# Turning half of the gated product in 32 by 32 blocks on VectorE in a routed feed-forward kernel

**Profile.** How to read it: one execution, slowest core, us unless ns; L and a number is a source line. 1 busy time by engine, 2 the same in 40 slices (tenths; PEclk the granted TensorE clock), 3 DMA queues, 4 the chain that set the end, 5 groups by cost and what they waited for, 6 DMA issues and landing times.

```text
span 384.7 us, 4945 instructions
## 1 busy us (share of the span) xinstructions
PE 263.4 (68%) x1074; PEld 171.8 (45%) x1075; DVE 175.6 (46%) x885; ACT 106.9 (28%) x370; POOL 55.0 (14%) x71
## 2 busy tenths in 40 slices
PE   6794000000007796844699999999999999999991
PEld 2583000000006584633446566566566566656661
DVE  3653599999999687438322122122122122112210
ACT  1564000006878416740112122122112212212210
POOL 8000000000000002200300122211122221211111
PEclk9699555555556999855699999999999999999998
DMA  7813999980000000031100115871915501182102
GB/s 184 222 32 100 120 302 294 423 374 8 0 2 0 0 2 1 1 112 61 41 7 9 27 29 181 273 269 20 346 31 201 180 14 26 14 300 68 14 2 26
DMA packets 21391, 41.48 MB, mean 108 GB/s; under 512 B 9225, under 2 KB 16745, under 8 KB 17841
## 3 DMA queue, kind: packets, MB, share of 16 engines
q1 hardware_dynamic: 14558, 35.74, 27.4%
q0 software_dynamic: 3072, 4.20, 6.4%
q10 hardware_dynamic: 3744, 1.36, 2.2%
HBM read 36.38 MB, written 4.91 MB: 107 GB/s over the span
## 4 chain that ended last, share of the span: by engine, by line
PE 36%; DVE 24%; issue 20%; DMA 10%; ACT 4%; POOL 4%; SPq 1%; POOLq 0%; ACTq 0%; DVEq 0%
PE bank L1270 15%; PE bank L1296 6%; DMA out<-big,target 5%; DVE reach L840 5%; DVE cost L777 4%; PE bank L1109 3%; PE bank L1171 3%; POOL out L459 2%; PE bank L1144 2%; DVE below L822 2%; DMA big<-distance_rows 2%; DMA shared<-ctx_t 2%; DVE cost L770 2%; DVE best L771 2%; PE bank L1286 2%
## 5 line engine op out<-in xcount | busy, mean ns | idle before, releaser
L1270 PE MATMUL bank<-weights,big 128*128 x256 | 116.9, 600 | 1.5 <-DVE big L1026 1.0
L1144 PE MATMUL bank<-attn_w,ident 128*128 128x256 f32 x58 | 17.8, 472 | 87.2 <-DVE reach L840 85.3
L1270 PEld LDWEIGHTS bank<-weights,big 128*128 128x128 f32 x256 | 49.2, 193 | 51.2 <-issue 49.7
L1296 PE MATMUL bank<-weights,big 128*128 x256 | 60.7, 380 | 0.7 <-DVE big L1040 0.5
L616 ACT ACTIVATE cost<-bank 128x512 f32<-128x512 f32 x32 | 19.1, 597 | 146.3 <-PE bank L1270 146.3
L1144 PEld LDWEIGHTS bank<-attn_w,ident 128*128 128x128 f32 x58 | 13.7, 242 | 89.9 <-issue 87.5
L1034 DVE TENSOR_TENSOR cost<-cost,bank 128x512 f32<-128x512 f32 x32 | 21.8, 682 | 63.9 <-ACT cost L616 63.9
L1296 PEld LDWEIGHTS bank<-weights,big 128*128 128x128 f32 x256 | 46.1, 190 | 6.2 <-issue 1.3
L1026 DVE TENSOR_SCALAR big<-bank,ln_w 128x128 f32<-128x128 f32 x32 | 11.7, 406 | 69.0 <-PE bank L1259 69.0
L441 POOL DMA_INDIRECT cost<-normed_rows,fetch x16 | 16.4, 1022 | 118.3 <-PE bank L1259 85.6
L459 POOL DMA_INDIRECT out<-big,target x16 | 25.3, 1583 | 55.4 <-DVE big L1040 55.4
(11 more groups left out here) (211 smaller groups left out, 308.0 us busy)
## 6 DMA issues: line engine op xcount, KB each, us to landing
weights<-gate_proj SPq DMA_DIRECT2D x8, 1024.0 KB, 4.9
weights<-up_proj SPq DMA_DIRECT2D x8, 1024.0 KB, 7.7
weights<-down_proj SPq DMA_DIRECT2D x8, 1024.0 KB, 10.0
shared<-ctx_t SPq DMA_DIRECT2D x8, 300.0 KB, 7.5
ctxn<-ctx_n SPq DMA_DIRECT2D x2, 1024.0 KB, 11.5
distance_rows<-turned SPq DMA_DIRECT2D x6, 143.8 KB
ctxn<-ctx_n SPq DMA_DIRECT2D x1, 840.0 KB, 17.3
xs<-x SPq DMA_DIRECT2D x1, 800.0 KB
```

Source lines behind the costliest of these rows:

```text
L1144: nc.tensor.matmul(bank[3][:, 0:256], ident[:, :], attn_w[:, 0, :], start=True, stop=True)
L1270: last = nc.tensor.matmul(bank[2 * k + q][:, :], tT[:, p, c, :], wflat[:, bass.ds(at + nc_o, 512)], start=(c == 0), stop=(c == HC - 1))
L1296: last = nc.tensor.matmul(bank[6][:, 0:H], hidT[:, q, f, :], wflat[:, bass.ds(at + o, H)], start=(q == 0 and f == 0), stop=(q == 1 and f = ...
```

**Timings so far.**

- measured times: 386.59 us median of 3 (386.26 to 386.97)
- profiled execution, its own time: 386.44 us
- its span in the profile: 384.7 us
- TensorE matmuls busy: 263.4 us, 68% of the span
- VectorE busy: 175.6 us, 46%
- ScalarE busy: 106.9 us, 28%
- expert tiles, by the number of scaled results (L1040): 16
- TensorE transposes of the product (L1286): 128 instructions, 19.2 us busy
- ScalarE copies of them (L622): 32 instructions, 594 ns each
- gate and up matmuls (L1270): 256 records, first at 190.4 us, last at 369.0 us

**Computes.**

```python
def _L0_ffn_ref(x, ln1_g, ln1_b, attn_w, ln2_g, ln2_b, gate_w, gate_proj, up_proj, down_proj):
    h = x + jnp.einsum('bsh,oh->bso', _layer_norm(x, ln1_g, ln1_b), attn_w)
    t = _layer_norm(h, ln2_g, ln2_b).reshape(-1, H)
    top_vals, top_idx = jax.lax.top_k(jnp.einsum('th,eh->te', t, gate_w), TOP_K)
    rw = jax.nn.softmax(top_vals, axis=-1)
    ...
    for e in range(NUM_EXPERTS):
        g = jnp.einsum('th,ih->ti', t, gate_proj[e])
        u = jnp.einsum('th,ih->ti', t, up_proj[e])
        oe = jnp.einsum('ti,hi->th', jax.nn.silu(g) * u, down_proj[e])
        out = out + comb[:, e:e + 1] * oe
    return h + out.reshape(B, S, H)
```

**Modification.** The first half of each tile's product (q = 0) is turned by 16 VectorE transposes. Each takes 32 partitions with four separate blocks of 32 columns, one for each group of 128 columns, and writes straight to SBUF. The second half stays with four TensorE transposes and a ScalarE copy. The first half's `turn_hidden` and `copy_hidden` leave the programs of TensorE and ScalarE; on VectorE the block transposes follow the first half's multiplication, and wait until the down product of the tile before has read the buffer.

```diff
@@ -615,12 +615,12 @@
                     act.wait_ge(s_hid, n - 1)
                 nc.scalar.activation(act_g[:, q, :], bank[q][:, :], ACT.Silu).then_inc(s_silu, 1)
 
-            def copy_hidden(n, q):
-                act.wait_ge(s_ht, n + 1)
-                if not isinstance(n, int) or n >= 2:
-                    act.wait_ge(s_down, n)
-                nc.scalar.activation(hidT[:, q, :, :], bank[4 + q][:, :].rearrange("p (f j) -> p f j", f=4),
-                                     ACT.Copy).then_inc(s_htc, 1)
+            def copy_hidden(t):
+                act.wait_ge(s_ht, t + 1)
+                if not isinstance(t, int) or t >= 1:
+                    act.wait_ge(s_down, 2 * t + 1)
+                nc.scalar.activation(hidT[:, 1, :, :], bank[5][:, :].rearrange("p (f j) -> p f j", f=4),
+                                     ACT.Copy).then_inc(s_htc[1], 1)
 
             act.wait_ge(s_table, 1)
             used = act.value_load(ends_i[0:1, NE - 1:NE], min_val=NE, max_val=NT)
@@ -628,23 +628,20 @@
             def tile(t, p):
                 with act.If(t < used):
                     silu(2 * t + 1, 1)
-                    copy_hidden(2 * t, 0)
                     with act.If(t + 1 < used):
                         silu(2 * t + 2, 0)
-                    copy_hidden(2 * t + 1, 1)
+                    copy_hidden(t)
 
             silu(0, 0)
             silu(1, 1)
-            copy_hidden(0, 0)
             silu(2, 0)
-            copy_hidden(1, 1)
+            copy_hidden(0)
             with act.Fori(0, (NT - 2) // 2) as i:
                 tile(2 * i + 1, 1)
                 tile(2 * i + 2, 0)
             with act.If(used > NT - 1):
                 silu(2 * NT - 1, 1)
-                copy_hidden(2 * NT - 2, 0)
-                copy_hidden(2 * NT - 1, 1)
+                copy_hidden(NT - 1)
 
         @block.vector
         def _(dve):
@@ -1027,11 +1024,21 @@
                                                    ln_w[:, 2, c:c + 1], ln_w[:, 3, c:c + 1], ALU.mult, ALU.add)
                 last.then_inc(s_in, 1)
 
-            def hidden(n, q):
-                dve.wait_ge(s_silu, n + 1)
-                if not isinstance(n, int) or n >= 2:
-                    dve.wait_ge(s_ht, n - 1)
+            def hidden(t, q):
+                dve.wait_ge(s_silu, 2 * t + q + 1)
+                if not isinstance(t, int) or t >= 1:
+                    dve.wait_ge(s_ht if q else s_htc[0], t)
                 nc.vector.tensor_tensor(hid[:, q, :], act_g[:, q, :], bank[2 + q][:, :], ALU.mult).then_inc(s_hid, 1)
+
+            def turn_hidden(t):
+                dve.wait_ge(s_hid, 2 * t + 1)
+                if not isinstance(t, int) or t >= 1:
+                    dve.wait_ge(s_down, 2 * t)
+                by_token = hid[:, 0, :].rearrange("s (f p) -> s f p", f=4)
+                for a in range(0, 128, 32):
+                    for o in range(0, 128, 32):
+                        last = nc.vector.transpose(hidT[o:o + 32, 0, :, a:a + 32], by_token[a:a + 32, :, o:o + 32])
+                last.then_inc(s_htc[0], 1)
 
             def scale(t, p):
                 dve.wait_ge(s_down, 2 * t + 3)
@@ -1044,23 +1051,27 @@
             inputs(0, 0)
             hidden(0, 0)
             inputs(1, 1)
-            hidden(1, 1)
-            hidden(2, 0)
+            turn_hidden(0)
+            hidden(0, 1)
+            hidden(1, 0)
+            turn_hidden(1)
 
             def whole_tile(t, p):
                 inputs(t + 1, 1 - p)
-                hidden(2 * t + 1, 1)
+                hidden(t, 1)
                 scale(t - 1, 1 - p)
-                hidden(2 * t + 2, 0)
+                hidden(t + 1, 0)
+                turn_hidden(t + 1)
 
             def tile(t, p):
                 with dve.If(t < used):
                     with dve.If(t + 1 < used):
                         inputs(t + 1, 1 - p)
-                    hidden(2 * t + 1, 1)
+                    hidden(t, 1)
                     scale(t - 1, 1 - p)
                     with dve.If(t + 1 < used):
-                        hidden(2 * t + 2, 0)
+                        hidden(t + 1, 0)
+                        turn_hidden(t + 1)
                 with dve.Else():
                     with dve.If(t - 1 < used):
                         scale(t - 1, 1 - p)
@@ -1072,7 +1083,7 @@
                 tile(2 * i + 1, 1)
                 tile(2 * i + 2, 0)
             with dve.If(used > NT - 1):
-                hidden(2 * NT - 1, 1)
+                hidden(NT - 1, 1)
                 scale(NT - 2, 0)
                 scale(NT - 1, 1)
             with dve.Else():
@@ -1278,17 +1289,16 @@
                 pe.wait_ge(s_in, t + 1)
                 gate_up(2 * t, 0, p, at)
 
-            def turn_hidden(n, q):
-                pe.wait_ge(s_hid, n + 1)
-                if not isinstance(n, int) or n >= 2:
-                    pe.wait_ge(s_htc, n - 1)
+            def turn_hidden(t):
+                pe.wait_ge(s_hid, 2 * t + 2)
+                if not isinstance(t, int) or t >= 1:
+                    pe.wait_ge(s_htc[1], t)
                 for f in range(4):
-                    last = nc.tensor.transpose(bank[4 + q][:, f * ST:(f + 1) * ST], hid[:, q, f * 128:(f + 1) * 128],
-                                               ident[:, :])
+                    last = nc.tensor.transpose(bank[5][:, f * ST:(f + 1) * ST], hid[:, 1, f * 128:(f + 1) * 128], ident[:, :])
                 last.then_inc(s_ht, 1)
 
             def down(n, q, t, p, at):
-                pe.wait_ge(s_htc, n + 1)
+                pe.wait_ge(s_htc[q], t + 1)
                 if q == 0 and (not isinstance(t, int) or t >= 1):
                     pe.wait_ge(s_o, t)
                 for f in range(4):
@@ -1306,11 +1316,10 @@
                     gate_up(2 * t + 1, 1, p, here)
                     with pe.If(t + 1 < used):
                         turn_in(t + 1, 1 - p, loads)
-                    turn_hidden(2 * t, 0)
                     down(2 * t - 1, 1, t - 1, 1 - p, place_of(t - 1))
                     with pe.If(t + 1 < used):
                         first_half(t + 1, 1 - p)
-                    turn_hidden(2 * t + 1, 1)
+                    turn_hidden(t)
                     down(2 * t, 0, t, p, here)
                 with pe.Else():
                     with pe.If(t - 1 < used):
@@ -1322,9 +1331,8 @@
             here = place_of(0)
             gate_up(1, 1, 0, here)
             turn_in(1, 1, 1)
-            turn_hidden(0, 0)
             first_half(1, 1)
-            turn_hidden(1, 1)
+            turn_hidden(0)
             down(0, 0, 0, 0, here)
             with pe.Fori(0, (NT - 2) // 2) as i:
                 tile(2 * i + 1, 1, i + 2)
```

More of the change, by code:

```diff
@@ L273, in align_and_route @@
         s_hid = sem("hidden_ready")
-        s_ht = sem("hidden_turned")
-        s_htc = sem("hidden_copied")
+        s_ht = sem("second_half_turned")
+        s_htc = [sem("first_half_turned"), sem("second_half_copied")]
         s_down = sem("down_ready")
@@ L1334, in _ @@
                 gate_up(2 * NT - 1, 1, 1, here)
-                turn_hidden(2 * NT - 2, 0)
                 down(2 * NT - 3, 1, NT - 2, 0, place_of(NT - 2))
-                turn_hidden(2 * NT - 1, 1)
+                turn_hidden(NT - 1)
                 down(2 * NT - 2, 0, NT - 1, 1, here)
```

**Forecast.** The prediction took TensorE to set the pace in a whole tile: 386.6 us, less 6.9 for its removed transposes, plus 0.5 lost in the first tile, gives 380.2 us. The range was 379.0 to 386.8 us.

**Effect.** Run time went up by 3.0%.

The changed kernel took 398.18 us (median of 4, 396.34 to 399.54) against 386.42 us for the kernel before (median of 4, 386.0 to 386.97): ratio 1.030, 95% interval 1.0256 to 1.0344. The profiled execution took 398.35 us, its span 396.6 us. The prediction said 380.2 us.

The account below looks back on a forecast made before the run.

Parts of the forecast that it names:

- TensorE sets the pace in a whole tile: Whole tile before the change: TensorE busy without a gap at full clock, VectorE working 2.49 us of 11.50, ScalarE 2.28.
- its four transposes are worth 0.43 us: One group of four TensorE transposes per tile removed: 0.43 us each, 6.9 us on the path for 16 tiles.
- the ScalarE copy saved: A ScalarE copy of 0.59 us per tile removed, off the path.
- the time of one block transpose back to back: On VectorE, sixteen block transposes of 128 elements per tile stream like elementwise operations and take 3.3 to 3.8 us.
- the slack: VectorE may turn for 4.5 us, from 286.25 to 290.74, before the input copies delay TensorE's gate product; 3.8 us fit.
- 305 ns apiece: At about this length per block transpose, TensorE's wait would take back just what was won and the time would stay.
- the first tile: Only here, with the second product multiplied after the block transposes, TensorE should lose about 0.5 us.
- The strongest way to slower: Block transposes don't stream: at 350 ns apiece 5.6 us, each tile 0.67 us more, kernel near 397 us; slower: chance 0.15.

**Why the prediction was wrong.**

**The main cause.** The changed kernel is 3.0% slower (398.18 against 386.42 us) because VectorE needs 5.04 us for the 16 block transposes of a tile, and they stand ahead of the input copies that TensorE's next gate product waits for. TensorE wins the 0.43 us of its own transposes and then loses 1.03 us at that wait (the gate product starts 0.94 us late and takes 0.09 us longer), so that a tile takes 12.01 instead of 11.41 us. With half the block transposes moved behind the input copies, and nothing taken away, a tile took 10.98 us; with the 16 replaced by four on all 128 partitions in the same place (0.89 us in all, the turning left incomplete), it took 10.98 us too.

**Right: TensorE sets the pace in a whole tile, and its four transposes are worth 0.43 us.** 11.41 - 0.43 is 10.98 us, and that is what a tile takes in both kernels whose block transposes don't hold up the input copies. Nothing is left over for the ScalarE copy saved, which the prediction put off the path.

**Wrong: the time of one block transpose back to back.** The prediction took it that block transposes stream like six elementwise operations of 160 elements (bf16, where the transposes are float32), which took 1.49 us together though one lasts 0.314 us, and put sixteen at 3.3 to 3.8 us, 0.21 to 0.24 each. This step decided the sign. Measured, they took 5.04 us, (5.04 - 0.303) / 15 = 0.316 us apart, which is more than the 0.303 us that one lasts: they don't overlap at all. That isn't a property of the transpose. On the same 32 partitions, transposes of 128 elements came 0.198 us apart, a little under the estimate; when input or output moved to other partitions from one to the next, they came 0.31 us apart, and plain copies went from 0.13 to 0.23 us. The kernel's 16 transposes are the 16 pairs of input and output partitions, so each one moves something. The rows that the estimate used were of operations that all stay on the same partitions.

The Trainium skill, "VectorE: DVE Perf Modes", section "Two Vector instructions with no wait between them", has a model in which an instruction whose input or output starts in another group of 32 partitions than the previous one's is held until every earlier Vector instruction has finished. The measured spacings agree: 0.314 and 0.313 us with one side moving against 0.198 us with none.

**Wrong: the slack.** The prediction gave VectorE 4.5 us, until the input copies would end just when the gate product began. At 5.04 us that makes a wait of 0.54 us, but it was 1.03 us; so the slack was 4.0 us. In the timeline after the change the missing half microsecond is in four places. The block transposes began 0.27 us after the gate product ahead of them, not 0.17 us (294.22 against 293.95). The input copies began 0.04 us after the last transpose (299.26 to 299.30). The gate product began 0.24 us after their end (300.03 to 300.27), and these matmuls took 3.69 instead of 3.60 us. The end of one row and the start of another were taken as if they could touch. In a whole tile of the kernel before, TensorE never waits for the input copies, so its rows don't show that handover; but at the first gate product of its expert stage the same 0.24 us stood in its trace, from 189.40 + 0.73 = 190.13 to 190.37:

```profile
189.40 0.73 DVE L1026 TENSOR_SCALAR big<-bank,ln_w 128x128 f32<-128x128 f32 x2 [3.42 <-PE bank L1259]
190.37 8.91 PE L1270 MATMUL bank<-weights,big 128*128 x16 [1.02 <-DVE big L1026]
```

Had the transposes overlapped and taken 3.3 us, even the smaller slack would have held them. But the statement that 305 ns apiece would only take back the gain was wrong with it: at 316 ns the kernel lost 0.60 us a tile. By the measured slack the gain is gone when the turning takes 4.0 + 0.43 = 4.4 us, about 0.28 us apiece (an estimate; no run had that length).

**Wrong in size: the first tile.** There the second product is multiplied behind the block transposes, and 0.5 us was expected to be lost. TensorE waited 1.83 us for it, and the part of the first tile behind its first 16 gate and up matmuls took 8.94 instead of 6.89 us, 2.05 us more. Of that, 5.04 - 3.8 = 1.2 us is the longer turning. With the four short transposes it was 6.89 us again, so the TensorE transposes removed there gained nothing: the prediction counted 0.43 us in all 16 tiles. It also passed over the last tile, where the same order of VectorE's work made TensorE wait 0.77 us. The part from the last second half to the end took 18.53 us against 18.70 before and 18.14 with the four short transposes.

**The sum.** 14 tiles at 0.60 us are 8.40 us, the first tile 2.05 us, the end of the kernel 0.17 us less: 10.3 us of the 11.8 us between the medians. The runs don't tie the rest to the change. In the traces, the stages ahead of the experts ended 1.8 us later than in the first trace of the kernel before, but 0.4 us earlier than in the second. The expert stage's first 16 gate and up matmuls took 8.91 and 7.13 us in two traces of the kernel before and 8.72 us after the change. With them went the mean granted clock over these matmuls, 0.80, 1.00 and 0.81: all at the upper of its two levels in the one, a mixture of both in the others. Why it differed the runs don't show.

**The other side, as it was named.** The strongest way to slower was that the transposes don't stream and take longer than the slack, with about 397 us. That is what happened, but at 316 ns instead of the 350 ns assumed and with a smaller slack than assumed; that the two errors nearly cancel, and 397 comes close to 398.18, is luck. This way to slower was given a chance of 0.15.

**What to carry to other kernels.**

Price a new series of instructions by rows whose neighbours are alike in what they touch, not only in their width: on VectorE, short instructions that move between groups of 32 partitions cost their full duration each (0.31 us for 128 elements), those that stay overlap (0.20 us). When work is put on an idle engine ahead of something the bottleneck waits for, take the handovers off the slack, which here came to half a microsecond in four places. If the sum comes near the slack, split the work around the urgent piece: here that turned 12.01 us a tile into 10.98 us with no instruction less.

**What the runs showed of the hardware.**

Spacing of independent float32 operations back to back on VectorE, 128 elements per partition:

| | same partitions | input or output moves |
|---|---|---|
| transpose, 32 partitions | 0.198 us | 0.313 to 0.315 us |
| transpose, 64 or 96 partitions | 0.200 us | not tried |
| transpose, 128 partitions | 0.199 us | |
| copy, 32 partitions | 0.13 us | 0.232 us (both move) |
| copy, 128 partitions | 0.131 us | |

The number of partitions makes no difference. Strides of 128 elements between runs of 32 cost nothing where partitions change (eight took 2.51 us with them and 2.52 us without), and next to nothing on 128 partitions (0.203 us apart in the kernel's own place against 0.199 us). From 128 to 512 elements (four in 2.46 us, 0.675 us each, so 0.595 us apart) a transpose grows by (0.595 - 0.199) / 384 = 1.03 ns an element. The Trainium skill, "Vector Engine (DVE) Microarchitecture Reference", section "The reshape front-end and per-opcode configuration", says that the transposing array is pipelined to sustain one element per cycle per lane. The measured slope agrees: it is that of the 1.0417 ns a column that the same page's section "Measured stream behaviour on trn2" states for one element per cycle.

Thirty-two wide, eight transposes took 0.86 us at 0.178 us each, (0.86 - 0.178) / 7 = 0.097 us apart. So short operations that stay on their partitions overlap by nearly half. The section "The DRAIN you can't avoid" of the Trainium skill's "VectorE: DVE Perf Modes" has the next operation start only when the pipeline is empty, and adds that one that isn't held starts earlier. The measurement agrees with both: operations that change partitions didn't overlap, and these did.
